# Layer 2's grouped attention: row sums beside the exponential, their inverses on diagonals that multiply the probabilities while they are turned

## The chip, the cores and the metric

The kernel runs on one core of a Trainium2 chip. Its time is the device time of one execution, in microseconds (us). The engines of the core work side by side and wait for one another by semaphores: TensorE (PE in the profile; PEld is its loading of weights), VectorE (DVE), ScalarE (ACT), GpSimd (POOL), and SyncE (SP), which issues transfers. Each engine takes its own list of instructions strictly in order.

## The reference

The kernel computes four layers, each with an attention, a second attention or mixing step, and experts. The change lies in one of these twelve stages, the attention of layer 2, a causal attention with a linear position bias, 32 query heads and 16 key heads of 64 columns, over 8 sequences of 128 tokens:

```
qkv = inputs @ W_qkv                       # 128 -> 32*64 + 2*16*64
k, v repeated twice over the heads
scores = einsum('bhqd,bhkd->bhqk', q, k) / sqrt(64) + slope[h] * (key - query)
scores = where(query >= key, scores, -inf)
out = einsum('bhqk,bhkd->bhqd', softmax(scores), v)
x = x + out.reshape(B, S, 32*64) @ W_out
```

All of it is in 32-bit floats.

## The kernel before

The program is written for each engine by hand: one function per stage and engine (`layer2_attention_pe`, `_act`, `_dve`, `_pool`), called in the same order on each engine, with every wait written out. So each engine's order is that of the text.

The stage runs twice (`i` = 0, 1), over four sequences each; a run is called a half here. A half is cut into 32 units (`UNITS`): 4 groups (`GROUPS`) of 8. A unit is 4 heads of one sequence, that is 4 score tiles of 128 x 128, side by side in one tile of 128 x 512. A loop over `UNITS + 5` steps is a pipeline written by hand: at a step, TensorE projects the outputs of unit step-5, turns back the heads of unit step-4, forms the values of unit step-3, transposes the probabilities of unit step-2 and, at every second step, forms the scores of two units (one in bank 0, one in bank 1). At its end, in the first three groups, it computes one of eight projections of the next group into bank 4 (`project_part`); the copies out of bank 4 (`project_part_out`, which all stand on line 341 in the profile) fall to ScalarE and VectorE in turn, and the next projection waits for the copy before it.

On the other engines a unit is handled so:

- VectorE: line 2567 scales the scores and adds the bias, from PSUM into the tile `a`; 2571 takes the maximum of each row; 2573 subtracts it.
- ScalarE: 2522 takes the exponential of all 512 columns.
- TensorE: 2451 transposes the four tiles (products of `a` with the identity in TensorE's transposing mode); ScalarE copies the result into `p` (2518).
- TensorE: 2443 multiplies each head's `p` with its `v`, which has a 65th column of ones, so that the row sums of the probabilities come out in that column.
- VectorE: 2552 inverts the sums, 2556 multiplies the heads' outputs with them into `oo`.
- TensorE: 2430 turns `oo` back, ScalarE copies it to `oT` (2512), and 2419 multiplies it with the output weights, adding up in bank 7 over all units.

After the last unit VectorE copies bank 7 to x (2577); bank 7 began with x. The second half's steps also hold the first work of the next stage (`layer2_cross_ahead_*`): among it VectorE's statistics at step 4 and its centring at step 6, which needs GpSimd's rstd (293). GpSimd has nothing else to do in this stage; it goes on to the clears (2719) and the bias (406) of the next.

## Time and profile before

| | |
|---|---|
| median of 3 runs | 1328.36 us (1323.77 to 1329.89) |
| profiled execution | 1329.42 us, its span 1327.5 us |
| PE busy | 1044.0 us, 79% of the span |
| DVE busy | 821.9 us, 62% |
| ACT busy | 613.4 us, 46% |
| POOL busy | 270.8 us, 20% |
| mean granted clock | 0.892 |

A row of a group of instructions reads: line, engine, operation, what it writes and reads, how many; after the bar the busy time in us and the mean duration of one in ns; after the second bar how long the engine stood idle just before such instructions, and what ended that. In a timeline the first number is the start in us from the span's start, the second the duration; runs of like instructions are put together, and idle time before them stands in brackets. A 32-bit product appears as two records of TensorE, a transpose as one.

### The profile page before, as it was taken

To read this page: it belongs to the slowest core of one execution; us is meant where nothing else is said; L and a number is where in the kernel's file an instruction comes from. 1 tells how busy PE (TensorE), PEld (TensorE's weight loads), DVE (VectorE), ACT (ScalarE), POOL (GpSimd) and SP (SyncE) were. 2 spreads that over 40 slices of the span, in tenths; PEclk is the share of its full clock that TensorE was granted. 3 is DMA by queue.
4 is the path that set the end of the run, shared out by engine and by line. 5 is a ranking of instruction groups with operands and counts; after the bars stand their busy time and mean duration, and the time that the engine had idled before them with its cause. 6 is when DMAs were issued, how large, how long until landed. Compare 5 with 4: busy or idle time off the path is not lost. (4 is left out here: it accounts for less than half of the span.)

```text
span 1327.5 us, 22222 instructions
## 1 busy us (share of the span) xinstructions
PE 1044.0 (79%) x8349; PEld 807.7 (61%) x8349; DVE 821.9 (62%) x1934; ACT 613.4 (46%) x1304; POOL 270.8 (20%) x378
## 2 busy tenths in 40 slices
PE   5367786783997667889989988998679971787998
PEld 4334454453983356679967775778358860456898
DVE  4788985863436458642367776776776766864322
ACT  1168884661655446545434443444112223763443
POOL 2254531752223135200000000000220022111000
PEclk9679988885998768899999999999779995887999
DMA  7200000003563000110000000000202000000000
GB/s 239 82 1 1 1 1 17 1 1 95 153 187 127 1 1 2 41 56 1 1 1 1 2 0 1 1 1 1 108 10 118 1 1 0 1 1 1 0 1 17
DMA packets 31977, 42.47 MB, mean 32 GB/s; under 512 B 7592, under 2 KB 25632, under 8 KB 30592
## 3 DMA queue, kind: packets, MB, share of 16 engines
q1 hardware_dynamic: 30848, 38.95, 8.8%
q0 software_dynamic: 1024, 2.10, 0.5%
q8 instruction: 68, 1.11, 0.3%
q14 instruction: 37, 0.30, 0.1%
HBM read 35.54 MB, written 5.51 MB: 31 GB/s over the span
## 5 line engine op out<-in xcount | busy, mean ns | idle before, releaser
L293 POOL TENSOR_TENSOR norm_rstd<-norm_std,minus_half 128x4 f32<-128x4 f32 x24 | 25.4, 1060 | 563.0 <-DVE norm_std L288 563.0
L1287 ACT ACTIVATE arena<-bank,w_L_ffn_b1T 128x512 f32<-128x512 f32 x128 | 86.8, 688 | 99.8 <-PE bank L1229 99.3
L1264 PEld LDWEIGHTS bank<-bufB,arena 128*128 128x128 f32 x1024 | 118.7, 192 | 2.2
L1264 PE MATMUL bank<-bufB,arena 128*128 128x128 f32 x1024 | 119.5, 275 | 0.0
L1324 DVE SCALAR_TENSOR_TENSOR x<-bank,gate_c,x 128x128 f32<-128x128 f32 x128 | 36.0, 344 | 115.6 <-PE bank L1264 115.3
L545 ACT ACTIVATE arena<-arena 128x128 f32<-128x128 f32 x256 | 80.4, 395 | 45.0 <-DVE arena L553 45.0
L2522 ACT ACTIVATE arena<-arena 128x512 f32<-128x512 f32 x64 | 40.3, 630 | 123.5 <-DVE arena L2573 123.5
L1229 PE MATMUL bank<-x_high,w_low 128*128 128x512 f32 x200 | 86.1, 431 | 9.7 <-DVE w_low L1238 7.1
L1229 PE MATMUL bank<-x_high,w_high 128*128 128x512 f32 x200 | 80.7, 403 | 0.0
L1229 PE MATMUL bank<-x_low,w_high 128*128 128x512 f32 x200 | 80.7, 403 | 0.0
L2443 PE MATMUL bank<-arena 128*128 128x65 f32 x512 | 64.5, 269 | 0.0
L2443 PEld LDWEIGHTS bank<-arena 128*128 128x128 f32 x512 | 62.4, 192 | 1.3 <-issue 1.0
L2567 DVE SCALAR_TENSOR_TENSOR arena<-bank,bufA 128x512 f32<-128x512 f32 x64 | 43.9, 685 | 28.2 <-PE bank L2469 28.2
L2382 PE MATMUL bank<-xnT,bufA 128*128 128x512 f32 x96 | 51.4, 635 | 11.9 <-ACT arena L341 11.9
L514 PE MATMUL bank<-arena 128*128 128x512 f32 x64 | 40.1, 720 | 18.9 <-DVE arena L474 18.9
L2419 PEld LDWEIGHTS bank<-arena 128*128 128x128 f32 x256 | 36.8, 191 | 27.3 <-issue 13.9
L307 PE MATMUL bank<-ident,xc 128*128 128x128 f32 x96 | 21.4, 354 | 39.1 <-DVE xc L299 39.0
L1229 PEld LDWEIGHTS bank<-x_high,w_low 128*128 128x128 f32 x200 | 39.5, 198 | 18.8 <-DVE w_low L1238 7.6
L2839 ACT ACTIVATE arena<-bank 128x512 f32<-128x512 f32 x36 | 21.6, 599 | 63.0 <-PE bank L1229 63.0
L963 ACT ACTIVATE arena<-bank 128x512 f32<-128x512 f32 x64 | 36.7, 598 | 25.4 <-PE bank L939 25.0
L2419 PE MATMUL bank<-arena 128*128 128x128 f32 x256 | 40.8, 282 | 8.9 <-ACT arena L2512 8.9
L523 PE MATMUL bank<-ident,arena 128*128 128x128 f32 x256 | 41.0, 310 | 8.7 <-ACT arena L530 7.2
(492 smaller groups left out, 2608.1 us busy)
## 6 DMA issues: line engine op xcount, KB each, us to landing
bufB<-in_L_ffn_w SPq DMA_DIRECT2D x28, 256.0 KB, 3.0
bufA<-in_L_ffn_w SPq DMA_DIRECT2D x2, 2048.0 KB, 10.2
bufB<-in_L_ffn_W SPq DMA_DIRECT2D x2, 2048.0 KB, 11.7
bufB<-in_L_ffn_w SPq DMA_DIRECT2D x2, 2048.0 KB, 10.0
bufA<-in_L_ffn_Wgu SPq DMA_DIRECT2D x1, 2304.0 KB, 8.5
bufA<-in_L_attn_Wqkv SPq DMA_DIRECT2D x1, 2048.0 KB, 9.1
rows<-blank SPq DMA_DIRECT2D x2, 960.0 KB, 6.9
results<-arena SPq DMA_DIRECT2D x6, 256.0 KB
```

The costliest lines, as they stand in the source:

```text
L514: pe.matmul(banks[k % 2][:, :], qT[:, b * P:(b + 1) * P], m["kM"][k % 4].rearrange("p j t -> p (j t)"), start=True, stop=True).then_inc(s[ ...
L523: t = pe.transpose(banks[2 + n % 2][:, j * P:(j + 1) * P], tile[:, j * P:(j + 1) * P], ident[:, :])
L545: m = act.activation(tile[:, j * P:(j + 1) * P], tile[:, j * P:(j + 1) * P], ACT.Exp, bias=low[:, j:j + 1], scale=SCALE)
L963: act.activation(m["p"][n % 4], banks[4 + n % 2][:, :], ACT.Copy).then_inc(s["probs"].sem, 1)
L1229: m = pe.matmul(bank[:, :], a[:, ws], b[:, c], start=n == 0, stop=n == 2)
L1264: i = pe.matmul(bank[:, j * P:(j + 1) * P], h[:, f, j * P:(j + 1) * P], w2[:, u * FF + f * P:u * FF + (f + 1) * P], start=f == 0, stop=f = ...
L1287: act.activation(m["h"][k % 2][:, f, :], banks[f][:, :], ACT.Gelu, bias=b1[:, c:c + 1]).then_inc(g["hidden"].sem, 1)
L2382: o = pe.matmul(bank[:, :], w[:, c * P:(c + 1) * P], xnT[:, i * BANK:(i + 1) * BANK], start=True, stop=True)
L2419: o = pe.matmul(banks[7][:, u * P:(u + 1) * P], b2["oT"][k % 2][:, j * P:(j + 1) * P], b2_wo[:, c:c + P], start=False, stop=k == UNITS - 1 ...
L2443: o = pe.matmul(banks[5][:, hh * 65:hh * 65 + 65], b2["p"][(U0 + k) % 3][:, hh * P:(hh + 1) * P], b2["v"][gg % 2][:, h, :], start=True, st ...
L2522: act.activation(b2["a"][k % 4], b2["a"][k % 4], ACT.Exp).then_inc(g["exped"].sem, 1)
L2567: dve.scalar_tensor_tensor(tile, banks[r][:, :], 1.0 / np.sqrt(DH).item(), bias[:, h0:h0 + 4, :].rearrange("p h t -> p (h t)"), ALU.mult, ...
```

## The change

The row sums no longer come from a column of ones. ScalarE's exponential is cut into the four heads; each takes the lowest negated score as its bias by partition and scale -1, so that the subtraction falls into it, and gives the row's sum beside the tile (`accum_out`, into `sm`). VectorE scales with the opposite sign and takes the minimum instead of the maximum. VectorE inverts the four sums one step later; GpSimd multiplies the identity with them into four diagonal matrices (`over`, 128 x 512); and TensorE turns the probabilities by true products with these diagonals instead of transposes with the identity, so that they come out turned and divided at once. The values are then formed turned as well: `v` is the stationary operand, `p` the moving one, two heads in the upper and lower 64 partitions of bank 5 or 6, and the turn back of `oo` falls away. The copy to `oT` goes from ScalarE to VectorE. The products with the diagonals stand three steps behind the scores instead of two, the values four instead of three. On GpSimd the rstd that VectorE's centring at step 6 of the second half needs now stands between two of its 64 diagonal products, and the clears and the bias of the next stage come after all of them.

```diff
-                  v=[carve_late(PER * 4, DH + 1) for _ in range(2)], a=[carve_a(BANK) for _ in range(4)],
...
+                  v=[carve_late(PER * 4, DH) for _ in range(2)], a=[carve_a(BANK) for _ in range(6)],
+                  over=[carve_a(4, P) for _ in range(3)], p=[carve_late(BANK) for _ in range(3)],
...
 def layer2_attention_pe(pe):
...
                     k = step - 4
                     if 0 <= k < UNITS:
-                        pe.wait_ge(*g["weighed"](U0 + k + 1))
...
-                        for j in range(2):
-                            o = pe.transpose(banks[6][:, j * P:(j + 1) * P], b2["oo"][k % 2][:, j * P:(j + 1) * P],
-                                             ident[:, :])
-                        o.then_inc(g["heads_back"].sem, 1)
-                    k = step - 3
-                    if 0 <= k < UNITS:
...
-                        for hh in range(4):
-                            h = 4 * u + 2 * (hh // 2) + r
-                            o = pe.matmul(banks[5][:, hh * 65:hh * 65 + 65], b2["p"][(U0 + k) % 3][:, hh * P:(hh + 1) * P],
-                                          b2["v"][gg % 2][:, h, :], start=True, stop=True)
+                        for j in range(2):
+                            for t in range(2):
+                                o = pe.matmul(banks[5 + k % 2][64 * t:64 * t + 64, j * P:(j + 1) * P],
+                                              b2["v"][gg % 2][:, 4 * u + 2 * j + r, :],
+                                              b2["p"][(U0 + k) % 3][:, (2 * j + t) * P:(2 * j + t + 1) * P], start=True,
+                                              stop=True)
                         o.then_inc(g["valued"].sem, 1)
-                    k = step - 2
+                    k = step - 3
                     if 0 <= k < UNITS:
-                        pe.wait_ge(*g["exped"](U0 + k + 1))
+
+                        pe.wait_ge(*g["over_sum"](U0 + k + 1))
...
                         for j in range(4):
-                            o = pe.transpose(banks[2 + k % 2][:, j * P:(j + 1) * P],
-                                             b2["a"][k % 4][:, j * P:(j + 1) * P], ident[:, :])
+                            o = pe.matmul(banks[2 + k % 2][:, j * P:(j + 1) * P], b2["a"][(U0 + k) % 6][:, j * P:(j + 1) * P],
+                                          b2["over"][(U0 + k) % 3][:, j, :], start=True, stop=True)
...
 def layer2_attention_act(act):
...
-                        act.activation(b2["oT"][k % 2], banks[6][:, 0:2 * P], ACT.Copy).then_inc(g["oT"].sem, 1)
...
-                        act.wait_ge(*g["lowered"](U0 + k + 1))
-                        act.activation(b2["a"][k % 4], b2["a"][k % 4], ACT.Exp).then_inc(g["exped"].sem, 1)
+                        n = U0 + k
+                        act.wait_ge(*g["lowest"](n + 1))
+                        for j in range(4):
+                            tile = b2["a"][n % 6][:, j * P:(j + 1) * P]
+                            o = act.activation(tile, tile, ACT.Exp, bias=b2["mn"][n % 8][:, j:j + 1], scale=-1.0,
+                                               accum_out=b2["sm"][n % 8][:, j:j + 1])
+                        o.then_inc(g["exped"].sem, 1)
                         if k // GU + 1 < GROUPS:
                             project_part_out(act, "A", i, k // GU + 1, k % GU)
...
 def layer2_attention_pool(pool):
...
+            for n in range(2 * UNITS):
+
+                pool.wait_ge(*g["inverse"](n + 1))
+                if n >= 3:
+                    pool.wait_ge(*g["probs_turned"](n - 2))
+                pool.tensor_tensor(b2["over"][n % 3], bc(ident[:, :], 1, 4), bc(b2["rs"][n % 4], 2, P),
+                                   ALU.mult).then_inc(g["over_sum"].sem, 1)
+                if n == UNITS + 4:
+                    rstd_pool(pool, "L2_xattn", 0)
...
 def layer2_attention_dve(dve):
...
-                    k = step - 3
+                    k = step - 1
                     if 0 <= k < UNITS:
...
+                        n = U0 + k
+                        dve.wait_ge(*g["exped"](n + 1))
+                        if n >= 4:
+                            dve.wait_ge(*g["over_sum"](n - 3))
+                        dve.reciprocal(b2["rs"][n % 4], b2["sm"][n % 8]).then_inc(g["inverse"].sem, 1)
+                    k = step - 4
+                    if 0 <= k < UNITS:
                         dve.wait_ge(*g["valued"](U0 + k + 1))
...
+                        dve.tensor_copy(b2["oT"][k % 2], banks[5 + k % 2][:, 0:2 * P]).then_inc(g["oT"].sem, 1)
...
+                    dve.wait_ge(*g["masked"](n + 1))
+                    dve.tensor_reduce(b2["mn"][n % 8], tile.rearrange("p (j t) -> p j t", t=P), AX.X,
+                                      ALU.min).then_inc(g["lowest"].sem, 1)
                     if gg + 1 < GROUPS:
                         project_part_out(dve, "V", i, gg + 1, k % GU)
```

VectorE's list in the middle of a half, two units with one copy of a projection, with the semaphores that each row waits for. Before:

```order
L2552 RECIPROCAL arena<-bank 128x4 [waits valued]
L2556 TENSOR_TENSOR arena<-bank,arena 128x256 [waits heads_back,dve_step]
L2567 SCALAR_TENSOR_TENSOR arena<-bank,bufA 128x512 [waits probs_turned,scored]
L2571 TENSOR_REDUCE arena<-arena 128x4 [waits masked]
L2573 TENSOR_TENSOR arena<-arena 128x512 [waits dve_step]
L341 COPY arena<-bank 128x512 [waits scored,made]
L2552 RECIPROCAL arena<-bank 128x4 [waits valued]
L2556 TENSOR_TENSOR arena<-bank,arena 128x256 [waits heads_back,dve_step]
L2567 SCALAR_TENSOR_TENSOR arena<-bank,bufA 128x512 [waits probs_turned,scored]
L2571 TENSOR_REDUCE arena<-arena 128x4 [waits masked]
```

The same place of the changed kernel:

```order
L2547 RECIPROCAL arena<-arena 128x4 [waits over_sum,exped]
L2553 COPY arena<-bank 128x256 [waits projected,valued]
L2563 SCALAR_TENSOR_TENSOR arena<-bank,bufA 128x512 [waits probs_turned,scored]
L2567 TENSOR_REDUCE arena<-arena 128x4 [waits masked]
L341 COPY arena<-bank 128x512 [waits scored,made]
L2547 RECIPROCAL arena<-arena 128x4 [waits over_sum,exped]
L2553 COPY arena<-bank 128x256 [waits projected,valued]
L2563 SCALAR_TENSOR_TENSOR arena<-bank,bufA 128x512 [waits probs_turned,scored]
L2567 TENSOR_REDUCE arena<-arena 128x4 [waits masked]
```

The reciprocal waited for `valued`, a product of an older unit on TensorE; now it waits for `exped`, the exponentials of the unit whose reduction stands in the rows just above it. The subtraction is gone.

ScalarE's list at the same place, two steps. Before:

```order
L2512 ACTIVATE arena<-bank 128x256 [waits projected,heads_back]
L2518 ACTIVATE arena<-bank 128x512 [waits valued,probs_turned]
L2522 ACTIVATE arena<-arena 128x512 [waits lowered]
L341 ACTIVATE arena<-bank 128x512 [waits scored,made]
L2512 ACTIVATE arena<-bank 128x256 [waits projected,heads_back]
L2518 ACTIVATE arena<-bank 128x512 [waits valued,probs_turned]
L2522 ACTIVATE arena<-arena 128x512 [waits lowered]
```

And of the changed kernel:

```order
L2502 ACTIVATE arena<-bank 128x512 [waits valued,probs_turned]
L2509 ACTIVATE arena<-arena 128x128 [waits lowest]
L2509 ACTIVATE arena<-arena 128x128 x3
L341 ACTIVATE arena<-bank 128x512 [waits scored,made]
L2502 ACTIVATE arena<-bank 128x512 [waits valued,probs_turned]
L2509 ACTIVATE arena<-arena 128x128 [waits lowest]
L2509 ACTIVATE arena<-arena 128x128 x3
```

One exponential of 512 columns became four of 128, and the copy of a projection out of bank 4 (line 341) stands behind all four.

## Rows read from the trace of the kernel before

**Rows 1.** Table of stretches: busy us (instructions) of each engine, clock, DMA.

```profile
700.00:720.00 20.00, 18.90 (x154) 15.60 (x151) 15.22 (x29) 8.99 (x19) 0.00 (x0) 1.00 0.00 1
780.00:800.00 20.00, 16.89 (x151) 14.88 (x149) 12.15 (x26) 8.58 (x19) 0.00 (x0) 1.00 0.00 1
```

**Rows 2.** Groups of instructions in the stage, 677 to 934 us.

```profile
L2571 DVE TENSOR_REDUCE arena<-arena 128x4 f32<-128x512 f32 x64 | 43.9, 686 | 2.2
L2567 DVE SCALAR_TENSOR_TENSOR arena<-bank,bufA 128x512 f32<-128x512 f32 x64 | 43.9, 685 | 28.2 <-PE bank L2469 28.2
L2522 ACT ACTIVATE arena<-arena 128x512 f32<-128x512 f32 x64 | 40.3, 630 | 123.5 <-DVE arena L2573 123.5
L2556 DVE TENSOR_TENSOR arena<-bank,arena 128x256 f32<-128x256 f32 x64 | 27.1, 424 | 2.2
L341 ACT ACTIVATE arena<-bank 128x512 f32<-128x512 f32 x28 | 16.3, 581 | 6.9 <-PE bank L2382 5.8 <-PE bank L2386 1.1
L2552 DVE RECIPROCAL arena<-bank 128x4 f32<-128x4 f32 x64 | 11.6, 181 | 22.0 <-PE bank L2443 22.0
```

**Rows 3.** Timeline of TensorE, one pair of units in the second group.

```profile
720.23 0.61 PE L2419 MATMUL bank<-arena 128*128 128x128 f32 x4
...
720.89 1.00 PE L2443 MATMUL bank<-arena 128*128 128x65 f32 x8
721.73 0.61 PE L2451 MATMUL bank<-ident,arena 128*128 128x128 f32 x4
722.27 1.16 PE L2469 MATMUL bank<-arena 64*128 64x128 f32 x16
723.36 1.12 PE L2382 MATMUL bank<-xnT,bufA 128*128 128x512 f32 x2
724.32 0.61 PE L2419 MATMUL bank<-arena 128*128 128x128 f32 x4
...
726.80 1.12 PE L2382 MATMUL bank<-xnT,bufA 128*128 128x512 f32 x2 [0.37 <-ACT arena L341]
727.76 0.50 PE L2419 MATMUL bank<-arena 128*128 128x128 f32 x3
```

**Rows 4.** Timeline of VectorE: scaling of units 0, 24 and 31, copy to x.

```profile
678.60 0.69 DVE L2567 SCALAR_TENSOR_TENSOR arena<-bank,bufA 128x512 f32<-128x512 f32 x1 [1.59 <-PE bank L2469]
...
768.66 0.69 DVE L2567 SCALAR_TENSOR_TENSOR arena<-bank,bufA 128x512 f32<-128x512 f32 x1 [0.88 <-PE bank L2469]
...
790.65 0.68 DVE L2567 SCALAR_TENSOR_TENSOR arena<-bank,bufA 128x512 f32<-128x512 f32 x1
...
800.17 0.69 DVE L2577 COPY x<-bank 128x512 f32<-128x512 f32 x1 [1.72 <-PE bank L2419]
```

**Rows 5.** Layer 0's exponentials by head: their group, four in the timeline.

```profile
L545 ACT ACTIVATE arena<-arena 128x128 f32<-128x128 f32 x256 | 80.4, 395 | 45.0 <-DVE arena L553 45.0
...
82.22 1.28 ACT L545 ACTIVATE arena<-arena 128x128 f32<-128x128 f32 x4 [0.90 <-DVE arena L553]
```

**Rows 6.** Timeline of TensorE: products in four column tiles of the next stage.

```profile
952.23 1.08 PE L2681 MATMUL bank<-arena,bufB 128*32 128x128 f32 x32
```

**Rows 7.** Groups of instructions: ScalarE's smallest form over 128 partitions.

```profile
L3057 ACT ACTIVATE arena<-arena 128x1 f32<-128x1 f32 x1 | 0.2, 203 | 4.7 <-DVE arena L3138 4.7
```

**Rows 8.** Groups of GpSimd's instructions: a masked product, rstd, clears, bias.

```profile
L474 POOL TENSOR_TENSOR arena<-arena,mask 128x512 f32<-128x512 f32 x31 | 32.1, 1039 | 0.0
L293 POOL TENSOR_TENSOR norm_rstd<-norm_std,minus_half 128x4 f32<-128x4 f32 x24 | 25.4, 1060 | 563.0 <-DVE norm_std L288 563.0
L406 POOL TENSOR_TENSOR x<-x,w_L_xattn_bo 128x512 f32<-128x512 f32 x2 | 2.5, 1264 | 4.4 <-DVE xc L299 4.4
L2719 POOL MEMSET bufB<- 128x512 f32 x4 | 1.9, 525 | 0.0
```

More of the change, by code:

```diff
@@ L2325, in build_program @@
         b2 = dict(kT=[carve(KG, BANK) for _ in range(2)], qT=[carve(QG, BANK) for _ in range(2)],
-                  v=[carve_late(PER * 4, DH + 1) for _ in range(2)], a=[carve_a(BANK) for _ in range(4)],
-                  p=[carve_late(BANK) for _ in range(3)], oo=[carve_late(2 * P) for _ in range(2)],
-                  oT=[carve_late(2 * P) for _ in range(2)], rs=[carve_late(4) for _ in range(2)],
-                  mx=[carve_late(4) for _ in range(8)])
+                  v=[carve_late(PER * 4, DH) for _ in range(2)], a=[carve_a(BANK) for _ in range(6)],
+                  over=[carve_a(4, P) for _ in range(3)], p=[carve_late(BANK) for _ in range(3)],
+                  oT=[carve_late(2 * P) for _ in range(2)], mn=[carve_late(4) for _ in range(8)],
+                  sm=[carve_late(4) for _ in range(8)], rs=[carve_late(4) for _ in range(4)])
         b2_wo = arena[:, ARENA - 2048:ARENA]
@@ L2546, in layer2_attention_dve @@
                         layer2_cross_ahead_dve(dve, step)
-                    k = step - 3
+                    k = step - 1
                     if 0 <= k < UNITS:
-                        rs, oo = b2["rs"][k % 2], b2["oo"][k % 2]
-                        o3 = banks[5][:, 0:260].rearrange("p (h c) -> p h c", c=65)
+                        n = U0 + k
[5 more added lines that the diff above has]
+                    if 0 <= k < UNITS:
                         dve.wait_ge(*g["valued"](U0 + k + 1))
-                        dve.reciprocal(rs.unsqueeze(2), o3[:, :, DH:DH + 1]).then_inc(*dve_step.next())
-                        dve.wait_ge(*dve_step.now())
                         if U0 + k >= 2:
-                            dve.wait_ge(*g["heads_back"](U0 + k - 1))
-                        dve.tensor_tensor(oo.rearrange("p (h c) -> p h c", c=DH), o3[:, :, 0:DH], bc(rs, 2, DH),
-                                          ALU.mult).then_inc(g["weighed"].sem, 1)
+                            dve.wait_ge(*g["projected"](U0 + k - 1))
+                        dve.tensor_copy(b2["oT"][k % 2], banks[5 + k % 2][:, 0:2 * P]).then_inc(g["oT"].sem, 1)
                     k = step
@@ L2560, in layer2_attention_dve @@
                         continue
-                    gg, r = k // GU, k % 2
-                    tile, mx, h0 = b2["a"][k % 4], b2["mx"][k % 8], 4 * (2 * gg + r)
-                    t3 = tile.rearrange("p (j t) -> p j t", t=P)
-                    dve.wait_ge(*g["scored"](U0 + k + 1))
-                    if U0 + k >= 4:
-                        dve.wait_ge(*g["probs_turned"](U0 + k - 3))
-                    dve.scalar_tensor_tensor(tile, banks[r][:, :], 1.0 / np.sqrt(DH).item(),
-                                             bias[:, h0:h0 + 4, :].rearrange("p h t -> p (h t)"), ALU.mult,
-                                             ALU.add).then_inc(g["masked"].sem, 1)
-                    dve.wait_ge(*g["masked"](U0 + k + 1))
-                    dve.tensor_reduce(mx, t3, AX.X, ALU.max).then_inc(*dve_step.next())
-                    dve.wait_ge(*dve_step.now())
-                    dve.tensor_tensor(t3, t3, bc(mx, 2, P), ALU.subtract).then_inc(g["lowered"].sem, 1)
+                    gg, r, n = k // GU, k % 2, U0 + k
+                    tile, h0 = b2["a"][n % 6], 4 * (2 * gg + r)
+                    dve.wait_ge(*g["scored"](n + 1))
+                    if n >= 6:
+                        dve.wait_ge(*g["probs_turned"](n - 5))
+                    dve.scalar_tensor_tensor(tile, banks[r][:, :], -1.0 / np.sqrt(DH).item(),
+                                             bias[:, h0:h0 + 4, :].rearrange("p h t -> p (h t)"), ALU.mult,
+                                             ALU.subtract).then_inc(g["masked"].sem, 1)
+                    dve.wait_ge(*g["masked"](n + 1))
+                    dve.tensor_reduce(b2["mn"][n % 8], tile.rearrange("p (j t) -> p j t", t=P), AX.X,
+                                      ALU.min).then_inc(g["lowest"].sem, 1)
                     if gg + 1 < GROUPS:
```

31 lines of the change are left out of this document (7 added, 24 removed).

## The prediction

> **What bounds the kernel now.** I read the table of stretches first. In layer 2's attention TensorE is busy 18.9 of 20 us while projections run beside the units, and 16.9 of 20 in the last group, at a granted clock of 1.00 in both, the 2.4 GHz level [rows 1]. The groups of instructions say who waits: ScalarE stands 123.5 us before its 64 exponentials, always for VectorE, while VectorE stands 28 us for scores [rows 2]. So ScalarE has room, VectorE some, TensorE hardly any.
>
> The timeline of TensorE gives the price list of a unit [rows 3]. From 720.23 to 720.89 run the projection of an older unit and the turn back of heads, six records in 0.66 us: 0.44 and 0.22. The values follow (0.84 to 721.73), four transposes of probabilities (0.54 to 722.27), the scores of two units (1.09 to 723.36), and a projection of the next group (0.96 to 724.32). A pair of units takes 727.76 - 720.23 = 7.53 us, in which TensorE's own work is 2 x (0.66 + 0.84 + 0.54 + 0.96) + 1.09 = 7.1; the rest is chiefly a 0.37 us stop for ScalarE's copy out of bank 4. On VectorE the scaling of the first unit starts at 678.60, of unit 24 at 768.66, of unit 31 at 790.65, and x is copied out at 800.17 for 0.69 us [rows 4]. A half therefore splits into 90.1 us for 24 units with projections, 22.0 for the last seven steps (3.14 each) and 10.2 of draining: 122.3 us; the second half has the same units.
>
> **What the change takes off.** VectorE loses the subtraction (0.69 us by its neighbour, the reduction, over as many elements) and the weighing of 256 columns (0.42, row L2556); it gains a copy of 256 columns from PSUM, which I price at the same 0.42 as the nearest row (between 0.18, row L2552, and 0.69, row L2567). ScalarE loses the copy of the turned heads, which becomes that VectorE copy. TensorE loses the turn back, 0.22. Its four transposes become four true products of the same operand and width: two records each instead of one, as in the projection, so 0.88 for 0.54. The values become eight records of 128 columns in two column halves. The trace has column tiles: 32 records in four quarters take 1.08 us [rows 6], which is 0.026 apart, a quarter of 0.105; in two halves I take 0.055 apart, 0.5 us with the change of tile. The upper end is no overlap at all, 0.87. A unit with half a pair of scores and a projection is then 0.44 + 0.50 + 0.87 + 0.55 + 0.96 = 3.32 us, 6.64 a pair, 0.2 a unit below before. TensorE alone would let the kernel become faster.
>
> **What the change adds: a ring.** VectorE's list of a step now begins with the reciprocal of the sums of the unit just before it, and waits there for that unit's four exponentials. Behind it in its queue stand the copy of oT, the scaling of the next unit and its reduction; and the next exponentials wait for that reduction. So exponential, reciprocal, copy, scaling and reduction follow one another in a ring, once a unit. Before, VectorE never waited for the exponential of the unit in hand: it went on to the next scaling while ScalarE worked. Its length: on VectorE reciprocal 0.10 (0.18 less the overlap with an independent follower), copy 0.34, scaling 0.72, reduction 0.73, each with its hand-over as the timeline spaces such rows, and 0.04 across to ScalarE: 1.94 us [rows 2, 4]. To it comes E, the four exponentials.
>
> E without the sums has a row: the same form elsewhere in this kernel, 128 columns with a bias by partition, takes 0.395 each, and four in a row take 1.28 us [rows 5], where one exponential of 512 takes 0.63 now [rows 2]. What it costs to write out a sum no row shows. Call it a per unit, for four sums. It is nothing if the sum leaves with the tile. If each sum is a small instruction of its own, the nearest row is a 128 x 1 activation of 0.203 us [rows 7]: overlapped with both neighbours by the 0.1 us that the rows of four show, 0.1 each, so a = 0.4; started only after its exponential has ended, 0.19 each, a = 0.76; with no overlap on either side the four cost 4 x (0.395 + 0.203) = 2.4, a = 1.1. I take 0.76: a sum is complete only when the last element is, so the reading has to stand behind its exponential.
>
> The Trainium skill (VectorE: DVE Perf Modes, "Two Vector instructions with no wait between them") says that an operation which also writes out its accumulator is two instructions, the operation and a read of the accumulator. It says so of VectorE; if ScalarE is built alike, a = 0 falls away and the sum is that of 0.4 or more. No row here shows either.
>
> **The sum.** In the last group nothing but the ring binds: 1.94 + 1.28 + a = 3.22 + a a unit, so 3.98, where before had 3.14. In the groups with projections a longer chain goes through a pair. ScalarE's copy out of bank 4 now stands behind the four exponentials in its list; TensorE's next projection waits for it; and behind that in TensorE's queue stand projection of oT, values, products and the scores of the next pair. E - 0.1 + 0.6 (copy) + 0.96 + 0.44 + 0.50 + 0.87 + 1.16 (scores) + 1.45 (scaling and reduction) + 0.1 of hand-overs gives 7.27 + a = 8.03 for a pair against 7.53; twice the ring is 7.96, just below. Twelve pairs cost 12 x 0.50 = 6.0 us, seven last steps 7 x 0.84 = 5.9. Draining: scaling, reduction and exponentials of the last unit 3.5; then 1.5 until unit 30's products start, since unit 29's copy stands behind the last exponentials on ScalarE; then two rounds of products and copy, values, VectorE's copy, projection and the copy to x, 6.5: 11.5 against 10.2, so 1.3. A half grows by 13.2, the program by about 27 us.
>
> Costed at nothing: GpSimd's diagonals. A product of 128 x 512 with a broadcast operand takes 1.04 us there [rows 8], between the reciprocal and the product a whole step later, some 4 us; if that cover goes, it shows only in draining, where it is counted as hidden behind unit 29's values. GpSimd's queue delays two things. The rstd of the next stage (1.06, [rows 8]) now stands behind unit 36's diagonals: 2.1 us after that reciprocal, and VectorE's centring asks for it after about 2.4 us of its own work, or while it would wait for exponentials anyway; at worst 0.3 us. Four clears of 0.53 and a bias of 1.26 [rows 8], 3.4 us, now come after the last diagonals, about 7 us before x is out. The clear of ones in v is gone from an idle queue.
>
> **Against the runs.** The profiled execution took 1329.42 us (span 1327.5), 1.06 above the median of 1328.36. 1329.4 + 27 = 1356.4, and 1 less against the median; I say 1356. About 0.5%, 6.6 us, can be told from no change.
>
> **Rivals.**
> - The sums are cheap, each pipelined (a = 0.4): pairs 7.67 (+1.7 in twelve), last steps 3.62 (+3.4), draining +1: 6.1 a half, 1341. For it: activations overlap by 0.1 us in every list of this trace [rows 5]. Against it: the reading depends on its neighbour.
> - The sums are free (a = 0): pairs 7.27 (-3.1), last steps 3.22 (+0.6), draining +0.6: -1.9 a half, 1325, no change that can be told.
> - Faster: the chain through bank 4 does not hold, because E is short. Then TensorE's own 6.64 a pair binds with its stops of about 0.2: 12 x (6.84 - 7.53) = -8.3 a half, 1313. It needs E near 0.85 in the pair chain (5.99 + E = 6.84); faster by 0.5% begins at E of about 1.15. The 1.28 us of four exponentials without sums speak against it [rows 5].
> - The sums stall their neighbours fully (a = 1.1), or the values' halves do not overlap (0.37 more a unit for TensorE, once in a pair's chain). The first gives units of 4.32: 24 x 0.57 + 7 x 1.18 + 1.7, 23.6 a half, 1377; the second, with my a, 12 x 0.37 + 1 more a half, 1367.
> - The change does not do what it says: out, since the subtraction, the turn back and the weighing stand in no list any more.
>
> **How the numbers follow.** My case 0.47; cheap sums 0.20; free sums 0.13; stalled sums or no overlap of halves 0.15; faster 0.05. The prediction is the first. The range of 1334 to 1377 leaves out free sums and faster (0.18) and little of the stalled end. Slower by over 0.5%: 0.47 + 0.15 + 0.18 of cheap sums = 0.80. Within 0.5%: the rest of cheap sums and most of the free ones, 0.13. Faster: 0.07.
>
> **What would show it.** VectorE's reciprocal should be idle before it, for the exponential, for 1.4 to 2.0 us a unit, and that wait should be its longest; a unit should take about 4.0 us in all groups alike, the last group no faster than the first. Between a unit's exponentials a small instruction or a gap of 0.2 us should stand; E should be near 2.0. TensorE should stop more than now and its values take about 0.5 us a unit. The forecast is wrong if E stays near 1.3, if values or products take much longer than said, or if the granted clock falls from 1.00 as TensorE idles more.

## The result, and the profile after

| | before | changed |
|---|---|---|
| median of 10 runs, us | 1327.13 (1322.9 to 1332.06) | 1344.98 (1338.25 to 1349.7) |
| ratio, 95% interval | | 1.0133 [1.0107, 1.0159] |
| profiled execution, us (span) | 1329.42 (1327.5) | 1343.26 (1341.3) |

The change costs 17.9 us, 1.3%. The forecast was 1356, 11 us more; the time lies between it and the rival of cheap sums (1341).

Where the time went, as on [rows 4]: VectorE's scaling of units 0, 24 and 31 in the first half, and the copy to x.

```profile
674.82 0.69 DVE L2563 SCALAR_TENSOR_TENSOR arena<-bank,bufA 128x512 f32<-128x512 f32 x1 [1.59 <-PE bank L2460]
...
768.73 0.69 DVE L2563 SCALAR_TENSOR_TENSOR arena<-bank,bufA 128x512 f32<-128x512 f32 x1 [0.83 <-PE bank L2460]
...
793.86 0.68 DVE L2563 SCALAR_TENSOR_TENSOR arena<-bank,bufA 128x512 f32<-128x512 f32 x1
...
804.98 0.69 DVE L2572 COPY x<-bank 128x512 f32<-128x512 f32 x1 [0.80 <-PE bank L2417]
```

| first half, us | before | changed | gain or loss | forecast |
|---|---|---|---|---|
| 24 units with projections | 90.06 | 93.91 | +3.9 | +6.0 |
| seven last steps | 21.99 | 25.13 | +3.1 | +5.9 |
| draining | 10.21 | 11.81 | +1.6 | +1.3 |
| sum | 122.3 | 130.9 | +8.6 | +13.2 |

The second half, read in the same way, grew by 9.7 (123.70 to 133.44). The halves together lost 18.3 us; ahead of the stage and behind it the changed kernel's profiled execution was 4.5 us shorter (last section), which leaves the 13.8 between the two profiled executions.

The groups of instructions in the stage, 677 to 950 us, answer to [rows 2]:

```profile
L2509 ACT ACTIVATE arena<-arena 128x128 f32<-128x128 f32 x255 | 99.2, 390 | 90.7 <-DVE arena L2567 90.7
...
L2523 POOL TENSOR_TENSOR arena<-ident,arena 128x512 f32<-128x512 f32 x64 | 66.6, 1041 | 202.2 <-DVE arena L2547 155.8 <-PE bank L2442 46.4
...
L2509 ACT ACTIVATION_READ_ACCUMULATOR arena<-arena 128x1 f32 x255 | 47.6, 187 | 0.0
L2382 PE MATMUL bank<-xnT,bufA 128*128 128x512 f32 x82 | 45.7, 649 | 14.8 <-ACT arena L341 14.8
...
L2547 DVE RECIPROCAL arena<-arena 128x4 f32<-128x4 f32 x64 | 11.4, 178 | 92.5 <-ACT arena L2509 92.4
```

Two rows matter most. The reciprocal is idle for 92.5 us, 1.45 a unit, and for 92.4 of it what it waits for is ScalarE's exponentials: this was 22.0 for a product before. And ScalarE has a row that the program never wrote: a read of the accumulator, 128 x 1, 187 ns, one behind each exponential.

The timeline shows where they stand (a pair of units in the second group; start, duration, engine, line; in brackets the idle time before the row and what ended it):

```profile
720.74 0.69 DVE L2563 SCALAR_TENSOR_TENSOR arena<-bank,bufA 128x512 f32<-128x512 f32 x1 [0.83 <-PE bank L2460]
...
722.19 0.40 ACT L2509 ACTIVATE arena<-arena 128x128 f32<-128x128 f32 x1 [1.94 <-DVE arena L2567]
722.50 0.19 ACT L2509 ACTIVATION_READ_ACCUMULATOR arena<-arena 128x1 f32 x1
722.59 0.39 ACT L2509 ACTIVATE arena<-arena 128x128 f32<-128x128 f32 x1
...
723.65 0.19 ACT L2509 ACTIVATION_READ_ACCUMULATOR arena<-arena 128x1 f32 x1
723.74 0.57 ACT L341 ACTIVATE arena<-bank 128x512 f32<-128x512 f32 x1
723.87 0.18 DVE L2547 RECIPROCAL arena<-arena 128x4 f32<-128x4 f32 x1 [1.72 <-ACT arena L2509]
...
724.37 1.12 PE L2382 MATMUL bank<-xnT,bufA 128*128 128x512 f32 x2 [0.48 <-ACT arena L341]
...
725.33 0.61 PE L2417 MATMUL bank<-arena 128*128 128x128 f32 x4
...
725.87 0.66 PE L2431 MATMUL bank<-arena 128*64 128x128 f32 x8
...
726.46 1.16 PE L2442 MATMUL bank<-arena 128*128 128x128 f32 x8
...
727.54 1.16 PE L2460 MATMUL bank<-arena 64*128 64x128 f32 x16
...
728.74 0.69 DVE L2563 SCALAR_TENSOR_TENSOR arena<-bank,bufA 128x512 f32<-128x512 f32 x1 [0.83 <-PE bank L2460]
```

A read starts 0.09 us before its exponential has ended (722.50 against 722.59), and the next exponential starts 0.09 after the read has begun. So heads stand 0.39 apart here; without sums they stood 0.295 apart, since four took 1.28 of 0.395 each [rows 5]. The reads cost 4 x 0.093 = 0.37 a unit, and E, from 722.19 to the end of the last read at 723.84, is 1.65.

The pair takes 8.00 us, from 720.74 to 728.74, and the rows are the chain through bank 4: scaling and reduction 1.45, heads 1.55, copy out of bank 4 0.63, part of a projection 0.96, projection of oT 0.54, values 0.59, products 1.08, scores 1.20.

In the last group the reciprocal's wait is the same:

```profile
775.93 0.69 DVE L2563 SCALAR_TENSOR_TENSOR arena<-bank,bufA 128x512 f32<-128x512 f32 x1
...
777.38 0.40 ACT L2509 ACTIVATE arena<-arena 128x128 f32<-128x128 f32 x1 [1.53 <-DVE arena L2567]
...
779.06 0.18 DVE L2547 RECIPROCAL arena<-arena 128x4 f32<-128x4 f32 x1 [1.72 <-ACT arena L2509]
779.15 0.41 DVE L2553 COPY arena<-bank 128x256 f32<-128x256 f32 x1
...
779.48 0.68 DVE L2563 SCALAR_TENSOR_TENSOR arena<-bank,bufA 128x512 f32<-128x512 f32 x1
...
779.62 0.71 PE L2417 MATMUL bank<-arena 128*128 128x128 f32 x4 [1.27 <-DVE arena L2553]
...
781.93 1.16 PE L2460 MATMUL bank<-arena 64*128 64x128 f32 x16
...
782.59 0.18 DVE L2547 RECIPROCAL arena<-arena 128x4 f32<-128x4 f32 x1 [1.71 <-ACT arena L2509]
...
783.12 0.69 DVE L2563 SCALAR_TENSOR_TENSOR arena<-bank,bufA 128x512 f32<-128x512 f32 x1
```

The ring, from reciprocal to reciprocal, is 3.53 (779.06 to 782.59). A second loop goes through the same reciprocal: VectorE's copy of oT behind it releases TensorE at 779.62, and projection, values, products and scores end at 783.09, just as VectorE is free for the next scaling. It is run through once in a pair, 7.19 (775.93 to 783.12); two rings are 7.06. So this loop sets the pace of the group, with the ring 0.13 below it: 3.6 a unit where before had 3.14.

The granted clock is 1.00 in both stretches, as before; ScalarE is busier than it was [rows 1].

```profile
700.00:720.00 20.00, 18.66 (x152) 14.20 (x154) 11.29 (x25) 12.51 (x49) 5.54 (x6) 1.00 0.01 2
...
780.00:800.00 20.00, 16.20 (x154) 13.25 (x154) 9.10 (x21) 10.68 (x46) 5.56 (x6) 1.00 0.01 2
```

While a half was filling it fell in each kernel once, towards 1.2 GHz: in the first half of the kernel before (the first row) and in the second half of the changed one (the second row). TensorE had stood 2.31 and 2.60 us for bank 4 ahead of them.

```profile
684.00:688.00 4.00, 4.00 (x29) 3.18 (x28) 1.79 (x4) 0.60 (x1) 0.00 (x0) 0.74 0.00 0
...
820.00:824.00 4.00, 4.00 (x24) 2.74 (x20) 1.79 (x4) 2.44 (x13) 1.04 (x1) 0.57 0.00 0
```

### The profile page after: what moved, and what is told of

The parts are those of the page before. It is cut to its first block and busy times, and to the rows that moved or that the text cites. A ratio compares the mean times of both kernels' runs of the same rounds, so it can differ in the third digit from the quotient of the medians.

```text
span 1341.3 us, 22852 instructions
## 1 busy us (share of the span) xinstructions
PE 1050.0 (78%) x8477; PEld 797.6 (59%) x8477; DVE 773.5 (58%) x1870; ACT 661.1 (49%) x1688; POOL 337.4 (25%) x440
## 5 line engine op out<-in xcount | busy, mean ns | idle before, releaser
L2509 ACT ACTIVATE arena<-arena 128x128 f32<-128x128 f32 x256 | 99.6, 390 | 92.1 <-DVE arena L2567 92.1
L2523 POOL TENSOR_TENSOR arena<-ident,arena 128x512 f32<-128x512 f32 x64 | 66.6, 1041 | 202.2 <-DVE arena L2547 155.8
L545 ACT ACTIVATE arena<-arena 128x128 f32<-128x128 f32 x256 | 80.3, 395 | 42.2 <-DVE arena L553 42.2
L2442 PE MATMUL bank<-arena 128*128 128x128 f32 x512 | 74.2, 288 | 0.0
L2547 DVE RECIPROCAL arena<-arena 128x4 f32<-128x4 f32 x64 | 11.4, 178 | 92.5 <-ACT arena L2509 92.4
L2382 PE MATMUL bank<-xnT,bufA 128*128 128x512 f32 x96 | 52.1, 642 | 14.8 <-ACT arena L341 14.8
L2833 ACT ACTIVATE arena<-bank 128x512 f32<-128x512 f32 x36 | 21.6, 599 | 62.9 <-PE bank L1229 62.9
L2417 PE MATMUL bank<-arena 128*128 128x128 f32 x256 | 40.8, 282 | 12.4 <-DVE arena L2553 12.1
## 6 DMA issues: line engine op xcount, KB each, us to landing
bufA<-in_L_ffn_w SPq DMA_DIRECT2D x2, 2048.0 KB, 10.1
```

Of the source, the lines that this page charges most:

```text
L545: m = act.activation(tile[:, j * P:(j + 1) * P], tile[:, j * P:(j + 1) * P], ACT.Exp, bias=low[:, j:j + 1], scale=SCALE)
L2382: o = pe.matmul(bank[:, :], w[:, c * P:(c + 1) * P], xnT[:, i * BANK:(i + 1) * BANK], start=True, stop=True)
L2417: o = pe.matmul(banks[7][:, u * P:(u + 1) * P], b2["oT"][k % 2][:, j * P:(j + 1) * P], b2_wo[:, c:c + P], start=False, stop=k == UNITS - 1 ...
L2442: o = pe.matmul(banks[2 + k % 2][:, j * P:(j + 1) * P], b2["a"][(U0 + k) % 6][:, j * P:(j + 1) * P], b2["over"][(U0 + k) % 3][:, j, :], st ...
L2509: o = act.activation(tile, tile, ACT.Exp, bias=b2["mn"][n % 8][:, j:j + 1], scale=-1.0, accum_out=b2["sm"][n % 8][:, j:j + 1])
L2523: pool.tensor_tensor(b2["over"][n % 3], bc(ident[:, :], 1, 4), bc(b2["rs"][n % 4], 2, P), ALU.mult).then_inc(g["over_sum"].sem, 1)
```

## The experiments

The theory: two loops hold the changed kernel, the reciprocal's wait in the last group and ScalarE's copy behind the heads (bank 4) in the groups with projections, and the reads lengthen both. The rivals: the reads alone are the loss; TensorE's true products are; GpSimd's diagonals are late. Times of a pair are from VectorE's scalings, units 8 to 20 for the groups with projections ("pair"), 24 to 30 for the last group ("last pair"); the changed kernel has 8.00 and 7.20, the kernel before 7.53 and 6.46. Ratios are to the kernel before, on the same chip.

**The sums not read.**

```diff
...
-                            o = act.activation(tile, tile, ACT.Exp, bias=b2["mn"][n % 8][:, j:j + 1], scale=-1.0,
-                                               accum_out=b2["sm"][n % 8][:, j:j + 1])
+                            o = act.activation(tile, tile, ACT.Exp, bias=b2["mn"][n % 8][:, j:j + 1], scale=-1.0)
...
```

The lines left out set `sm` to 1 ahead of the stage.

> The exponentials of the changed kernel no longer write out their sums (the sums stand at 1, so this leaves out the division by them); all else is as changed. If the four reads of the sums are the whole loss (rival), the last group falls back to 6.5 us a pair or less, the groups with projections to 7.5, and the time to 1327 or below. If the reads only lengthen a ring and a chain that are there anyway (my theory), four heads take 1.28 instead of 1.65 us, a pair loses 0.37 in the groups with projections (8.00 to about 7.6) and twice that in the last group (7.2 to about 6.6), 13 us in all: about 1332. If TensorE's products are the loss (second rival), pairs with projections stay at 8.0.

1333.51 us, 1.002 [0.9998, 1.0042]; pair 7.63, last pair 6.83. Four heads and the reciprocal behind them, in the last group:

```profile
779.10 1.28 ACT L2509 ACTIVATE arena<-arena 128x128 f32<-128x128 f32 x4 [1.90 <-DVE arena L2571]
...
780.41 0.18 DVE L2551 RECIPROCAL arena<-arena 128x4 f32<-128x4 f32 x1 [1.34 <-ACT arena L2509]
```

E is the 1.28 forecast without sums, and a pair gives back 0.37 in both kinds of group, as one E of the pair does. For the last group twice that was expected (6.6 a pair), and that missed: not the ring, which has two E a pair, but the loop through TensorE, which has one, sets its pace. The reads are worth 13.0 of the 18.3 us that the stage lost (6.7 and 6.3 in the halves), 1.1% by the two ratios. They are not the whole loss: by its time the program can't be told from the kernel before, but its stage is still 5.4 us longer, the last pair 0.37 above before, and the reciprocal still waits 1.34 us.

**The reciprocal a step later**: VectorE asks for the exponentials of the unit before the last one.

```diff
-                    k = step - 1
+                    k = step - 2
...
-                if n == UNITS + 4:
+                if n == UNITS + 3:
                     rstd_pool(pool, "L2_xattn", 0)
```

> VectorE inverts the sums of a unit two steps after its scaling instead of one, so it no longer waits for the exponentials of the unit just before; nothing else moves, but for the rstd on GpSimd one unit earlier. If the ring VectorE-ScalarE binds the last group (my theory), VectorE's idle time before the reciprocal goes from 92 us to almost none, the last group falls from 7.2 to about 6.5 us a pair, the groups with projections stay at 8.0, since the chain through bank 4 and ScalarE's heads is untouched, and the time falls by about 8 us to 1337. If the ring binds everywhere, all pairs fall below 7 and the time to 1315. If TensorE's products are the loss (rival), nothing changes: 1345.

1339.44 us, 1.0065 [1.0044, 1.0087]; pair 8.00, last pair 6.50. The reciprocal's group:

```profile
L2547 DVE RECIPROCAL arena<-arena 128x4 f32<-128x4 f32 x64 | 10.9, 170 | 0.8 <-ACT arena L2509 0.8
```

Its idle time went from 92.5 to 0.8 us, and the groups with projections did not move at all: there VectorE merely waits for scores instead. So the reciprocal's wait holds the last group and no other. The edit takes it out of the ring and out of the loop through TensorE at once, so this run alone does not tell which of the two sets the pace.

**The copy out of bank 4 ahead of the heads** on ScalarE.

```diff
                         n = U0 + k
+                        if k // GU + 1 < GROUPS:
+                            project_part_out(act, "A", i, k // GU + 1, k % GU)
                         act.wait_ge(*g["lowest"](n + 1))
...
                         o.then_inc(g["exped"].sem, 1)
-                        if k // GU + 1 < GROUPS:
-                            project_part_out(act, "A", i, k // GU + 1, k % GU)
```

> On ScalarE the copy of a projection out of bank 4 stands ahead of the four exponentials of the step instead of behind them; nothing else moves. If the groups with projections are held by TensorE waiting for that copy behind the heads (my theory), its stop before the next projection (14.8 us in all) goes, pairs fall from 8.00 to about 7.4, the last group stays at 7.2, and the time falls by about 13 us to 1332. If the ring holds these groups too (rival), it moves by less than 3 us. If TensorE's own products hold them (second rival), it moves by less than 5 us.

1330.34 us, 1.0004 [0.9982, 1.0027]; pair 7.29, last pair 7.20. TensorE's idle time before its projection parts, 14.8 us for that copy, is gone:

```profile
L2382 PE MATMUL bank<-xnT,bufA 128*128 128x512 f32 x80 | 43.0, 630 | 0.8 <-ACT arena L341 0.7 <-DVE arena L341 0.2
```

So the copy behind the heads holds the groups with projections. With that wait gone a pair takes 7.29; TensorE's own work for one is 7.25, as the next run shows, and the reciprocal still waits for exponentials. Which of the two holds the 7.29 is not shown.

**Both of these.** The edits are those above.

> Both cures at once in the changed kernel: the sums are inverted two steps after the scaling, and the copy out of bank 4 stands ahead of the four exponentials. If ring and chain are two separate holds (my theory), the gains add: pairs with projections at 7.3 as with the copy alone, the last group at 6.5 as with the late inverse alone, some 25 us below the changed kernel, about 1321, which is below the kernel before. If they are one hold (rival), the second adds less than 3 us to the first: about 1328. If the ring was just hidden under the chain in the groups with projections, pairs fall below 7.1.

1317.12 us, 0.9922 [0.9894, 0.995]: 0.8% faster than before. Pair 7.25, last pair 6.50; the gains add. In the groups with projections TensorE alone is now the bound, in the stretch of [rows 1] and in its timeline:

```profile
700.00:720.00 20.00, 20.00 (x163) 15.00 (x162) 12.81 (x27) 14.29 (x56) 6.11 (x6) 1.00 0.01 1
```

```profile
700.56 0.61 PE L2417 MATMUL bank<-arena 128*128 128x128 f32 x4
701.10 0.66 PE L2431 MATMUL bank<-arena 128*64 128x128 f32 x8
701.69 1.16 PE L2442 MATMUL bank<-arena 128*128 128x128 f32 x8
702.68 1.02 PE L2382 MATMUL bank<-xnT,bufA 128*128 128x512 f32 x2
...
707.81 0.61 PE L2417 MATMUL bank<-arena 128*128 128x128 f32 x4
```

TensorE stops nowhere between 700.56 and 707.81: 7.25 is its own work for a pair in the changed form. The forecast had 6.64.

**Transposes in place of the true products.**

```diff
-                            o = pe.matmul(banks[2 + k % 2][:, j * P:(j + 1) * P], b2["a"][(U0 + k) % 6][:, j * P:(j + 1) * P],
-                                          b2["over"][(U0 + k) % 3][:, j, :], start=True, stop=True)
+                            o = pe.transpose(banks[2 + k % 2][:, j * P:(j + 1) * P],
+                                             b2["a"][(U0 + k) % 6][:, j * P:(j + 1) * P], ident[:, :])
```

> TensorE turns the probabilities by transposes with the identity again, still waiting for GpSimd's diagonals (this leaves out the division by the sums); all else is as changed. A transpose is one record where a product is two, so a unit gives TensorE 0.5 us back (1.08 to 0.54). If TensorE's products are the loss (rival), pairs fall by 1 us in the groups with projections, the last group falls too, and the time to 1320. If they stand once in a chain through bank 4 that is bound by a pair (my theory), pairs fall by about 0.5 (8.00 to 7.47), the last group stays at 7.2 since the ring holds it, and the time falls by about 14 us to 1331.

1338.37 us, 1.0055 [1.003, 1.0081]; pair 7.50 as expected, last pair 7.69 where 7.2 was expected. That missed, and the stretches of the last group (columns as in [rows 1], the clock third from the end) say why:

```profile
766.00:770.00 4.00, 4.00 (x32) 3.28 (x32) 1.65 (x4) 2.13 (x9) 1.07 (x2) 0.61 0.01 4
...
774.00:778.00 4.00, 3.44 (x41) 2.62 (x38) 2.14 (x5) 2.20 (x10) 1.04 (x1) 1.00 0.00 0
778.00:782.00 4.00, 2.35 (x16) 1.63 (x15) 1.79 (x4) 2.59 (x12) 1.04 (x1) 0.81 0.00 0
782.00:786.00 4.00, 4.00 (x36) 3.19 (x35) 1.78 (x4) 1.71 (x7) 1.04 (x1) 0.76 0.00 0
```

The granted clock fell, for parts of this group, from 2.4 GHz towards 1.2. The same group of instructions takes 0.66 us in one row and 1.12 in another:

```profile
777.27 0.66 PE L2431 MATMUL bank<-arena 128*64 128x128 f32 x8
...
781.02 1.12 PE L2431 MATMUL bank<-arena 128*64 128x128 f32 x8
```

Ahead of the two falls TensorE had stood for VectorE's copy, 1.90 us until 765.29 and 1.65 until 780.16. The run was repeated to see whether this comes back:

> The kernel with transposes once more (this leaves out the division by the sums), one look at the clock. In its first profile the last group of the first half took 7.69 us a pair and the granted clock was below 1.00 in stretches of it, where the changed kernel kept 1.00. If the clock fell because of this kernel's work, it falls in the last groups again and pairs there are longer than 7.2 us; if it was chance, they take 7.2.

1330.02 us, one run. Pair 7.50; last pair 7.29 in the first half and 7.47 in the second, at 0.93 from 770 to 795 us and 0.57 from 782 to 786. The fall recurs in the same group, by another amount; stops of 1.90 us (until 766.42) and 1.65 (until 773.49) were followed by a clock of 1.00 this time. The kernel with true products shows 1.00 in this group. So the 7.69 is the clock's; the pairs of the repeat that kept 1.00 take 7.07 to 7.09, two rings (7.06). Transposes shorten the loop through TensorE alone, and what is left is the ring: true products cost the last group 0.11 a pair here.

**The diagonals made twice** by GpSimd, 1.04 us more a unit.

```diff
+                pool.tensor_tensor(b2["over"][n % 3], bc(ident[:, :], 1, 4), bc(b2["rs"][n % 4], 2, P),
+                                   ALU.mult).then_inc(*pool_step.next())
+                pool.wait_ge(*pool_step.now())
                 pool.tensor_tensor(b2["over"][n % 3], bc(ident[:, :], 1, 4), bc(b2["rs"][n % 4], 2, P),
                                    ALU.mult).then_inc(g["over_sum"].sem, 1)
```

> GpSimd makes each unit's diagonals twice over, one after the other, 1.04 us more between the inverses and the products of every unit; all else as changed. If GpSimd's product is hidden behind the step between the inverse and its use (the prediction's step that costs it nothing), pairs stay at 8.00 and the last group at 7.2, only the two drains may grow by a microsecond each, and the time stays within 3 us of the changed kernel. If it stands on the ring (rival), each unit grows by 1 us, 64 us in all.

1346.65 us, 1.0145 [1.0118, 1.0173], against 1.0133 without; pair 8.00, last pair 7.19, draining 11.81 as without. The first eight units took 0.95 and 1.33 us longer in the two halves, but that is TensorE's clock: it was 0.72 from 676 to 680 us and from 816 to 820, and the scores behind took 2.08 us instead of 1.16. GpSimd's work is hidden, twice over. That rival falls.

**Transposes, with both waits mended.**

> Transposes with the identity (this leaves out the division by the sums), the late inverse and the copy ahead of the exponentials together: what the rest of the change would give if the division cost TensorE nothing. If TensorE's products are all that is left between the cured kernel and a faster one (my theory), pairs with projections fall from 7.25 by 0.9 to about 6.3, the last group from 6.50 to about 6.0, and the time to 1317 - 27 = 1290. If the granted clock falls as it did with the transposes before, it comes out well above that, 1300 or more.

1288.49 us, 0.9716 [0.9678, 0.9755]; pair 6.25, last pair 6.00, at a granted clock of 1.00 throughout the last group (746 to 766 us). Against the mended kernel with true products a pair is 1.00 shorter: a unit's four true products cost 0.50 us more than four transposes. TensorE's rows, again without a stop:

```profile
704.57 0.66 PE L2442 MATMUL bank<-ident,arena 128*128 128x128 f32 x4
705.07 1.02 PE L2382 MATMUL bank<-xnT,bufA 128*128 128x512 f32 x2
...
707.05 0.66 PE L2442 MATMUL bank<-ident,arena 128*128 128x128 f32 x4
707.64 1.16 PE L2460 MATMUL bank<-arena 64*128 64x128 f32 x16
```

Four transposes take 0.50 and 0.59 from start to start, where the true products above take 0.99 (701.69 to 702.68) and 1.08 (726.46 to 727.54). The run leaves out the division: it shows what it would be worth to divide elsewhere for nothing, and no such form was built.

**The kernel before, with the copy out of bank 4 moved** in the same way.

```diff
+                        if k // GU + 1 < GROUPS:
+                            project_part_out(act, "A", i, k // GU + 1, k % GU)
                         act.wait_ge(*g["lowered"](U0 + k + 1))
                         act.activation(b2["a"][k % 4], b2["a"][k % 4], ACT.Exp).then_inc(g["exped"].sem, 1)
-                        if k // GU + 1 < GROUPS:
-                            project_part_out(act, "A", i, k // GU + 1, k % GU)
```

> The kernel before, with its copy out of bank 4 ahead of the one exponential of 512 columns on ScalarE. If a pair there too is a chain through this copy (my theory: TensorE stops 0.37 us for it in a pair of 7.53, of which 7.09 is its own work), pairs fall to about 7.1, the last group stays at 6.46, and the time falls by about 12 us to 1316. If the copy was late only because the change put four exponentials ahead of it (rival), one exponential of 0.63 us is no hold and nothing moves: 1328.

1310.47 us, 0.9854 [0.9815, 0.9892]; pair 6.90, last pair 6.46. About 7.1 and 1316 were expected, so it gained more than the stop of 0.37 us [rows 3]. The transposes and the projection behind them, ahead of the stop in the kernel before (the first row) and in this run:

```profile
725.82 0.61 PE L2451 MATMUL bank<-ident,arena 128*128 128x128 f32 x4
...
720.11 0.60 PE L2451 MATMUL bank<-ident,arena 128*128 128x128 f32 x4
720.55 1.02 PE L2382 MATMUL bank<-xnT,bufA 128*128 128x512 f32 x2
721.41 0.61 PE L2419 MATMUL bank<-arena 128*128 128x128 f32 x4
```

From the transposes to the projection it was 0.98 (725.82 to 726.80) and is 0.44; the projection takes 0.86 instead of 0.96. So a stop that the trace lists as 0.37 cost the pair 0.63, and TensorE's own work for a pair of the kernel before is 6.90, not 7.1. The move was worth 16.5 us of the kernel before, nearly what the whole change lost.

**The kernel before, with the subtraction folded into the exponentials** (four heads with the negated lowest score as bias, sums still from the column of ones).

```diff
-                    dve.scalar_tensor_tensor(tile, banks[r][:, :], 1.0 / np.sqrt(DH).item(),
+                    dve.scalar_tensor_tensor(tile, banks[r][:, :], -1.0 / np.sqrt(DH).item(),
...
-                    dve.tensor_reduce(mx, t3, AX.X, ALU.max).then_inc(*dve_step.next())
-                    dve.wait_ge(*dve_step.now())
-                    dve.tensor_tensor(t3, t3, bc(mx, 2, P), ALU.subtract).then_inc(g["lowered"].sem, 1)
+                    dve.tensor_reduce(mx, t3, AX.X, ALU.min).then_inc(g["lowered"].sem, 1)
...
-                        act.activation(b2["a"][k % 4], b2["a"][k % 4], ACT.Exp).then_inc(g["exped"].sem, 1)
+                        for j in range(4):
+                            tile = b2["a"][k % 4][:, j * P:(j + 1) * P]
+                            o = act.activation(tile, tile, ACT.Exp, bias=b2["mx"][k % 8][:, j:j + 1], scale=-1.0)
+                        o.then_inc(g["exped"].sem, 1)
```

> One part of the change alone, on the kernel before: exponentials by head with the lowest negated score as bias, so that VectorE's subtraction goes; sums still from the column of ones, transposes, weighing and turn back as before. VectorE loses 0.69 us a unit, ScalarE takes 1.28 instead of 0.63, and nobody waits for ScalarE within a unit. My theory: nearly nothing, since the subtraction and the longer exponentials stand in the same place of one chain; pairs 7.5, last group 6.3 to 6.5, time 1323 to 1328. If VectorE's work was the bound (rival), the last group falls below 6 and the time to 1318 or less. If ScalarE's longer exponentials are the loss by themselves (second rival), it is slower by 8 us or more.

1322.61 us, 0.9958 [0.9934, 0.9982]; pair 7.45, last pair 6.38. This part of the change is a small gain by itself: 0.69 us of subtraction for 0.65 of longer exponentials on the same path.

**The two edits of the kernel before together.**

> The same with the copy out of bank 4 ahead of the four exponentials. My theory: as the kernel before with the copy alone, TensorE's own work in pairs (7.1) and a last group of 6.3: about 1313 to 1316. If VectorE's subtraction holds anything (rival), it gains 5 us or more beyond the copy alone.

1308.39 us, 0.9861 [0.9827, 0.9895]; pair 6.90, last pair 6.38. 1313 to 1316 was expected, again from 7.1 a pair. It can't be told from the moved copy alone (0.9854): both have the pair at 6.90, TensorE's own work, where folding in the subtraction gives nothing more. These two are the fastest with the whole computation.

## Why the prediction was right, and where it missed

**The ring**: right as a mechanism. It was given as 1.94 + E; the trace has 3.53 - 1.65 = 1.88. The later reciprocal took its wait away and gained only in the last group (-0.70 a pair). But it is not what sets that group's pace (below).

**The chain through bank 4**: right, and shown by moving the copy alone (-0.71 a pair). Its length, 8.03 against 8.00, is luck: two errors cancel, 0.39 too much for the heads and 0.40 too little for TensorE.

| part of a pair, us | forecast | trace |
|---|---|---|
| heads, to the copy's start | 1.94 | 1.55 |
| copy with hand-over | 0.65 | 0.63 |
| part of a projection | 0.96 | 0.96 |
| projection of oT | 0.44 | 0.54 |
| values | 0.50 | 0.59 |
| products | 0.87 | 1.08 |
| scores, to the scaling | 1.21 | 1.20 |
| scaling and reduction | 1.45 | 1.45 |

(The forecast's 0.1 of hand-overs is divided here between copy and scores.)

**The sums**: the term a was mis-sized, 0.76 for 0.37. The reason given, that a read stands behind its exponential, is half true: the read starts 0.09 us before that has ended, as all neighbours on ScalarE do [rows 5], and its own follower overlaps it too. The rival with 0.4 had the price right. The Trainium skill (VectorE: DVE Perf Modes, "Two Vector instructions with no wait between them") says of VectorE that such an operation is two instructions; the 256 reads show the same on ScalarE, and a = 0 was rightly the less likely.

**TensorE's work**: this step of the forecast failed. It said 3.32 us a unit, 0.2 less than before. The mended kernel, in which TensorE never stops, shows 3.63 (7.25 a pair); the kernel before with its copy moved runs 6.90 a pair, so the change costs TensorE 0.17 a unit. That the mended kernel is faster than the one before comes from the stops that went, not from less work. The column halves overlap as said (eight records in 0.66, 0.055 apart on the mean), but from one group to the next it takes 0.1 to 0.2 us more than the spacing of the records gives: the four records of the projection of oT, 0.11 apart, take 0.54, the values 0.59 for 8 x 0.055, the products 0.99 to 1.08 for 8 x 0.11. Sized so, the rival "faster" would have had pairs of 7.25 or more, 3.4 us off a half at best, where it was given 8.3.

**The last group**: forecast 3.98 a unit, alike with the others; measured 3.59, faster than the 4.00 elsewhere. The a explains 0.39 of it. That nothing but the ring binds there failed: the loop through TensorE is the longer one, 7.19 a pair to 7.06 for two rings. Three runs tell them apart: without the reads a pair fell by one 0.37 and not two, with transposes it fell to the two rings and no further, and with the later reciprocal, which cuts both, to 6.50.

**The sum**: 13.2 a half for 8.6 and 9.7. Of the 4.6 too many in the first half, 2.8 are a in the last steps and 2.1 the 24 units; draining was 0.3 short. Most of the 2.1 is the clock in the kernel before: its first eight units took 29.79 us in the first half, where the granted clock fell, and 28.27 in the second, where it stayed. (From unit 1's scaling to unit 2's it took 5.58 and 3.97.) Against the 28.27 the change costs these units 1.7 (29.93 and 29.96 now), where the forecast had 2.0, and the 16 after them 3.7 for 4.0. Without that fall the first half would have lost about 10.1 (an estimate, 8.6 and the 1.5 between 29.79 and 28.27), close to the second's 9.7.

**At nothing**: GpSimd (1.04 a unit forecast and found): right, by the doubled diagonals. The rstd and the clears: right, by the changed kernel's own trace, where the next stage's centring starts at 834.28, 0.07 after rstd has ended, with no idle time listed before it, and clears and bias are done 6 us before x is copied at 947.60. The forecast named a falling clock as a sign against it: the clock fell while the second half filled, at no cost that shows (29.96 for 29.93), and held 1.00 elsewhere in the stage.

**The chances**: slower was given 0.80 and is what came; the likeliest case was the wrong one of two that had the same mechanism, and its own time was 11 us high. (Its halves add up to 26.4 and about 1355; it said 27 and 1356.)

## What to carry to other kernels

Ask of every wait that a change writes whether it is for the work just before it: a reciprocal that asks for the unit in hand makes a ring of two engines, and asking a step later gave it back here, within the buffers that the change already had. Then ask what stands behind the lengthened instruction on its own queue: here a copy that had to free a bank cost more than the reciprocal's wait, and it had cost the kernel before 16.5 us as well. Price a group of products from start to start with the groups around it, not by the spacing of its records. And look at the clock of the filling steps before you compare two traces there.

## What the runs showed of the hardware that was not expected

- An activation that also writes its sum issues a second instruction of 187 ns on ScalarE; back to back it adds 0.093 us, not its own length.
- With transposes in place of products the granted clock fell in the last group (0.61, 0.81 and 0.76 in stretches of 4 us, 0.57 in the repeat), behind stops of TensorE of 1.65 to 1.90 us; in the repeat it stayed at 1.00 behind two such stops. With true products and stops of 1.27 to 1.40 there it stayed at 1.00, and so it did with transposes and stops of 1.05. While a half filled, it fell with true products too (0.57), and in the kernel before (0.74), each in one half and not in the other, behind stops of 2.60 and 2.31 us that both halves have. What decides is not shown.
- A stop of TensorE that the trace lists as 0.37 us cost 0.63 a pair: 0.54 between the starts of the groups around it, and 0.10 in the group behind it.
- All nine profiles of kernels in the changed form reach the first scaling at 672.7 to 674.9 us, the four in the form before at 676.2 to 678.7, though the code ahead of the stage is nearly the same. From 100 to 200 us the granted clock is 0.94 in the changed kernel and 0.90 in the one before. This was not followed; the medians' 17.9 us is close to the halves' 18.3.
